# Edge stage of a graph kernel: two banks for the output products, and another order of work on ScalarE and VectorE

## The diff under test

The output products get two banks used in turn, and the hidden product is written into the bank of the transposes, whose reading by ScalarE it follows in any case; so the next transposes wait for the reading of the hidden values too. ScalarE does the cross products of a group one group later, between the next group's exponentials and its hidden values (`crossed`), with a semaphore of its own (`u_ok`) for the end of the gathered vectors' reading; `enr` and `rr` get two buffers for it. VectorE's row for a group becomes: radial product, sum 0, divisor, sum 1, weights, scalar sum, its cross products, next group's largest, sum 2, one-hot matrices, scalar part, sum 3. Before, it was: radial product, divisor, weights with the one-hot matrices in between, scalar sum, cross products, sums 0 and 1, scalar part, sum 2, largest, sum 3. The numbers of the accumulator's places are read into registers each group after the radial product, where they were read every second group before it.

```diff
...
         en = ex[:, :, 64]
-        zs, z, rz, enr = (m.sb(n, [P, GT]) for n in ("zs", "z", "rz", "enr"))
-        rr = m.sb("rr", [P, GT, 3])
+        zs, z, rz = (m.sb(n, [P, GT]) for n in ("zs", "z", "rz"))
+        enr, rr = m.sb("enr", [P, 2, GT]), m.sb("rr", [P, 2, GT, 3])
...
         ps_x = m.ps("ps_x", [P, GT * P])
-        ps_h = m.ps("ps_h", [P, GT * P])
-        ps_p = m.ps("ps_p", [P, GT * P])
+        ps_h = ps_x
+        ps_p = [m.ps(f"ps_p{i}", [P, GT * P]) for i in range(2)]
...
         four = lambda t: t[:, 0:GT * P].rearrange("p (t c) -> p t c", t=GT)
...
 
                 for g in range(NG):
                     b = g % GB
-                    wait(e, uv_ok, g - GB + 1)
+                    wait(e, u_ok, g - GB + 1)
                     wait(e, o0_ok, g - GB + 1)
                     wait(e, xt_ps, g - GB + 1)
                     for j in range(GT):
...
                     sc = ps_s[:, 0:GT * SC0].rearrange("p (t c) -> p t c", t=GT)
                     e.tensor_reduce(nm[:, :], sc, AX.X, ALU.min).then_inc(nm_ok, 1)
 
-                def weights(g, between):
+                def divisor(g):
 
                     e.wait_ge(ex_ok, g + 1)
                     wait(e, rz_ok, g)
...
                     e.wait_ge(z_ok, g + 1)
                     wait(e, m0_ok, g)
                     e.reciprocal(rz[:, :], z[:, :]).then_inc(rz_ok, 1)
+
+                def weights(g, b):
+
                     e.wait_ge(rz_ok, g + 1)
-                    wait(e, uv_ok, g)
-                    e.tensor_tensor(enr[:, :], en, rz[:, :], ALU.mult).then_inc(enr_ok, 1)
-                    between()
+                    wait(e, u_ok, g - 1)
+                    e.tensor_tensor(enr[:, b % 2, :], en, rz[:, :], ALU.mult).then_inc(enr_ok, 1)
                     e.wait_ge(enr_ok, g + 1)
-                    e.tensor_tensor(rr[:, :, :], tiles(k["r"], g * GT, GT),
-                                    enr[:, :].unsqueeze(2).to_broadcast([P, GT, 3]), ALU.mult).then_inc(rr_ok, 1)
+                    wait(e, uv_ok, g - 1)
+                    e.tensor_tensor(rr[:, b % 2, :, :], tiles(k["r"], g * GT, GT),
+                                    enr[:, b % 2, :].unsqueeze(2).to_broadcast([P, GT, 3]), ALU.mult).then_inc(rr_ok, 1)
 
                 def slot_of(g):
                     return (g % (RING // GT)) * GT
...
                     e.wait_ge(p_ps, g + 1)
                     wait(e, m0_ok, g)
                     for t in range(GT):
-                        x = e.scalar_tensor_tensor(o0[:, t, :], G[:, b % GB, t, 448:512], cols(k["s2"], g * GT + t, 1), four(ps_p)[:, t, 0:64],
+                        x = e.scalar_tensor_tensor(o0[:, t, :], G[:, b % GB, t, 448:512], cols(k["s2"], g * GT + t, 1), four(ps_p[b % 2])[:, t, 0:64],
                                                    ALU.mult, ALU.add)
                     x.then_inc(o0_ok, 1)
 
...
 
                     n = GT - UA
                     e.wait_ge(rr_ok, g + 1)
-                    e.tensor_tensor(slot_v(b)[:, UA:GT, :, :], four(ps_p)[:, UA:GT, 64:128].unsqueeze(2).to_broadcast([P, n, 3, 64]),
-                                    rr[:, UA:GT, :].unsqueeze(3).to_broadcast([P, n, 3, 64]), ALU.mult).then_inc(ud_ok, 1)
+                    e.tensor_tensor(slot_v(b)[:, UA:GT, :, :], four(ps_p[b % 2])[:, UA:GT, 64:128].unsqueeze(2).to_broadcast([P, n, 3, 64]),
+                                    rr[:, b % 2, UA:GT, :].unsqueeze(3).to_broadcast([P, n, 3, 64]), ALU.mult).then_inc(ud_ok, 1)
 
                 def hots(blk, b):
                     wait(e, sum_ps, (blk - 1) * GT)
...
                     for b in range(UN):
                         g = it * UN + b
                         fixed = isinstance(g, int)
-                        if b % 2 == 0 and not (fixed and g < 2):
-                            to = walk_values(nc, e, k, "walk_n", g - 2, 2)
-                        if not (last and b + 2 >= UN):
+                        first = fixed and g < 2
+                        more = not (last and b + 2 >= UN)
+                        if more:
                             turn(g + 2, (b + 2) % UN, it + 1 if b + 2 >= UN else it)
-                        weights(g, lambda: None if fixed and g == 0 else hots(g - 1, b - 1))
+                        to = [] if first else walk_values(nc, e, k, "walk_n", g - 2)
+
+                        def single(j):
+                            if not first:
+                                add(g - 2, j, to[j])
+                        single(0)
+                        divisor(g)
+                        single(1)
+                        weights(g, b)
                         scalar_sum(g, b)
                         turned(g, b)
-                        for j in range(GT):
-                            if j == 2:
-                                scalar_part(g)
-                            if j == 3 and not (last and b == UN - 1):
-                                largest(g + 1)
-                            if not (fixed and g < 2):
-                                add(g - 2, j, to[b % 2 * GT + j])
+                        if not (last and b == UN - 1):
+                            largest(g + 1)
+                        single(2)
+                        if not (fixed and g == 0):
+                            hots(g - 1, b - 1)
+                        scalar_part(g)
+                        single(3)
                 turn(0, 0, 0)
                 turn(1, 1, 0)
                 largest(0)
...
 
                     e.wait_ge(xr_ok, g + 1)
                     wait(e, xt_sb, g)
+                    wait(e, h_sb, g)
                     for t in range(GT):
                         x = e.transpose(ps_x[:, t * P:(t + 1) * P], G[:, b % GB, t, 0:128], k["ident"][:, :])
                     x.then_inc(xt_ps, 1)
                     if not isinstance(g, int) or g > 0:
                         products(g - 1, (b - 1) % UN)
                     e.wait_ge(xt_sb, g + 1)
-                    wait(e, h_sb, g)
                     e.matmul(ps_h[:, :], k["WH"][:, :], XT[:, b % 2, :], start=True, stop=True).then_inc(h_ps, 1)
                     between(0)
                     between(1)
...
                     x.then_inc(sc_ps, 1)
 
                 def products(g, b):
-                    wait(e, ud_ok, g)
-                    wait(e, uv_ok, g)
+                    wait(e, ud_ok, g - 1)
+                    wait(e, uv_ok, g - 1)
                     for t in range(GT):
-                        x = e.matmul(ps_p[:, t * P:(t + 1) * P], XT[:, b % 2, t * P:(t + 1) * P], k["WO"][:, :],
+                        x = e.matmul(ps_p[b % 2][:, t * P:(t + 1) * P], XT[:, b % 2, t * P:(t + 1) * P], k["WO"][:, :],
                                      start=True, stop=True)
                     x.then_inc(p_ps, 1)
 
...
 
                 def exps(g):
                     e.wait_ge(nm_ok, g + 1)
-                    wait(e, m0_ok, g)
+                    wait(e, w_ok, g)
                     wait(e, z_ok, g)
                     wait(e, enr_ok, g)
                     for t in range(GT):
...
 
                     e.wait_ge(enr_ok, g + 1)
                     for t in range(GT):
-                        e.activation(ring[:, b * GT + t, D:RW], G[:, b % GB, t, 256:448], ACT.Identity, scale=enr[:, t:t + 1])
+                        x = e.activation(ring[:, b * GT + t, D:RW], G[:, b % GB, t, 256:448], ACT.Identity, scale=enr[:, b % 2, t:t + 1])
+                    x.then_inc(u_ok, 1)
+
+                def crossed(g, b):
+
                     e.wait_ge(rr_ok, g + 1)
                     e.wait_ge(ud_ok, g + 1)
                     for t in range(UA):
                         for c in range(3):
-                            x = e.activation(slot_v(b)[:, t, c, :], four(ps_p)[:, t, 64:128], ACT.Identity, scale=rr[:, t, c:c + 1])
+                            x = e.activation(slot_v(b)[:, t, c, :], four(ps_p[b % 2])[:, t, 64:128], ACT.Identity, scale=rr[:, b % 2, t, c:c + 1])
                     x.then_inc(uv_ok, 1)
 
                 def body(it, last=False):
...
                         if not end:
                             inputs(g + 1, (b + 1) % UN)
                         exps(g)
+                        if not (isinstance(g, int) and g == 0):
+                            crossed(g - 1, (b - 1) % UN)
                         if not end:
                             hidden(g + 1, (b + 1) % UN)
                         weighted(g)
                         vectors(g, b)
+                        if end:
+                            crossed(g, b)
                 inputs(0, 0)
                 hidden(0, 0)
                 body(0)
```

More of the change, by code:

```diff
@@ L649, in edges0 @@
             "xm_ok", "xs_ok", "xr_ok", "xt_ps", "xt_sb", "h_ps", "h_sb", "p_ps", "sc_ps"))
-        nm_ok, ex_ok, z_ok, rz_ok, enr_ok, rr_ok, o0_ok, uv_ok, ud_ok, m0_ok = (S(n) for n in (
-            "nm_ok", "ex_ok", "z_ok", "rz_ok", "enr_ok", "rr_ok", "o0_ok", "uv_ok", "ud_ok", "m0_ok"))
```

(2 more changed lines are left out.)

## What the kernel has to compute

```python
s0, s1 = _lin(x0[src], x1[src], ls0, ls1)
h0, h1 = _fctp(s0, s1, sh1, t1_00, t1_11, t1_01, t1_10)
h0, h1 = _lin(h0, h1, lh0, lh1)
sc = leaky_relu(h0) @ lsc * INV_MUL
full = concatenate([sc, zeros((E, 3 * MUL))], axis=-1)
act = softmax(full, axis=-1)
o0, o1 = _fctp(h0, h1, sh1, t2_00, t2_11, t2_01, t2_10)
msgs = act * concatenate([o0, o1.reshape(E, 3 * MUL)], axis=-1)
agg = segment_sum(msgs, dst, num_segments=n)
return atom_feature + agg
```

## The kernel as it stood

| | us |
|---|---|
| median of three runs | 2143.73 (2141.93 to 2146.11) |
| the profiled execution, its own time | 2142.73 |
| span of its trace | 2141.0 |
| busy in the span: TensorE, VectorE, GpSimd, ScalarE | 1641.8, 1582.3, 1213.1, 1110.2 |
| first to last gather of the edge stage (start times) | 147.3 to 880.1 |

### Profiler output for the unedited kernel

How to read it: one execution, slowest core, us unless ns; L and a number is a source line. 1 busy time by engine, 2 the same in 40 slices (tenths; PEclk the granted TensorE clock), 3 DMA queues, 4 the chain that set the end, 5 groups by cost and what they waited for, 6 DMA issues and landing times. The chain is left out here.

```text
span 2141.0 us, 37166 instructions
## 1 busy us (share of the span) xinstructions
PE 1641.8 (77%) x8640; PEld 1328.2 (62%) x8641; DVE 1582.3 (74%) x3887; ACT 1110.2 (52%) x3875; POOL 1213.1 (57%) x1226
## 2 busy tenths in 40 slices
PE   1668889888888988846796777777777774529997
PEld 0456777777777777734355556555665553429996
DVE  4636988889888889868246999999999997522222
ACT  0127888878778888703115445444444433504443
POOL 0018877878777778400107777777777740534444
PEclk9658999999999999978798999999999997559998
DMA  2135545545445555315777666666666663338984
GB/s 89 40 123 149 148 139 142 148 136 145 138 133 142 142 148 144 79 56 167 244 262 202 191 178 175 177 180 177 172 176 181 178 165 125 113 104 204 216 209 121
DMA packets 141810, 329.46 MB, mean 154 GB/s; under 512 B 20811, under 2 KB 61804, under 8 KB 141510
## 3 DMA queue, kind: packets, MB, share of 16 engines
q0 software_dynamic: 80624, 246.10, 41.5%
q1 hardware_dynamic: 59894, 81.29, 12.4%
q10 hardware_dynamic: 1120, 0.23, 0.1%
HBM read 267.62 MB, written 61.00 MB: 153 GB/s over the span
## 5 line engine op out<-in xcount | busy, mean ns | idle before, releaser
L1279 POOL DMA_INDIRECT att_G<-vq,k_src_s x424 | 462.8, 1092 | 184.4 <-issue 114.6
L673 POOL DMA_INDIRECT edges_G<-tab,k_src_i x400 | 408.2, 1021 | 239.9 <-SPq L656 130.2
L1447 PE MATMUL att_ps_a<-att_G,k_X 128*128 128x264 f32 x848 | 218.5, 401 | 79.5 <-DVE att_G L1354 79.5
L793 PE MATMUL edges_ps_a<-edges_ring,edges_hot 128*128 x848 | 255.7, 384 | 0.3 <-DVE l_acc L747 0.3
L1408 PE MATMUL att_ps_k<-l_K,att_hotT 128*128 x848 | 210.4, 392 | 30.5 <-ACT att_hotT L1483 19.4
L1447 PEld LDWEIGHTS att_ps_a<-att_G,k_X 128*128 128x128 f32 x848 | 154.6, 192 | 122.6 <-DVE att_G L1354 97.7
L794 PE MATMUL edges_ps_a<-edges_ring,edges_hot 128*128 x848 | 208.5, 328 | 0.0
L1483 ACT ACTIVATE att_hotT<-att_ps_t 128x512 f32<-128x512 f32 x106 | 63.3, 597 | 263.1 <-PE att_ps_t L1400 263.1
L747 DVE TENSOR_TENSOR l_acc<-l_acc,edges_ps_a 128x256 f32 x424 | 175.3, 413 | 27.3 <-DVE l_acc L747 20.5
L1408 PEld LDWEIGHTS att_ps_k<-l_K,att_hotT 128*128 128x128 f32 x848 | 155.3, 193 | 60.4 <-issue 42.8
L1363 DVE TENSOR_TENSOR l_acc<-l_acc,att_ps_a 128x264 f32 x424 | 177.7, 419 | 18.2 <-DVE l_acc L1363 13.0
(11 more groups left out here) (364 smaller groups left out, 3719.8 us busy)
## 6 DMA issues: line engine op xcount, KB each, us to landing
l_acc<-in_W SPq DMA_DIRECT2D x56, 512.0 KB, 4.3
xg<-l_acc POOLq DMA_DIRECT2D x5, 3354.0 KB, 33.3
xg<-l_acc SPq DMA_DIRECT2D x3, 3354.0 KB, 24.0
l_acc<-xg SPq DMA_DIRECT2D x56, 129.0 KB, 4.0
att_G<-vq,k_src_s POOLq DMA_INDIRECT x424, 3.7
tab<-nodes_row SPq DMA_DIRECT2D x25, 256.0 KB, 2.0
edges_G<-tab,k_src_i POOLq DMA_INDIRECT x400, 3.6
vq<-qkv_row SPq DMA_DIRECT2D x25, 256.0 KB, 7.8
```

The lines of the kernel that those rows point to most:

```text
L673: e.indirect_dma_start(out=G[:, b, j, :], out_offset=None, in_=d["tab0"], in_offset=bass.IndirectOffsetOnAxis(ap=cols(k["src_i"], g * GT + ...
L793: e.matmul(ps_a[j][:, 0:D], hot[:, b % 2, j, :], cols(flat, slot, D), start=True, stop=False)
L1279: e.indirect_dma_start(out=G[:, (g % NB) * GT + j, :], out_offset=None, in_=d["vq"], in_offset=bass.IndirectOffsetOnAxis(ap=k["src_s"][:, ...
L1447: e.matmul(ps_a[s % 4][:, 0:A], hot[:, g % 12, j, :], G[:, (g % NB) * GT + j, 0:A], start=True, stop=True).then_inc(sum_ps, 1)
```

## Forecast, written ahead of the run

The prediction took a loop through VectorE, ScalarE and TensorE as the old limit, and the fullest row as the new one. Some 80 steady groups at 0.3 us less, about 24 us, gave 2120 us, between 2094 and 2142.

## On the chip

Faster: a run takes 2.7% less time than it did.

The changed kernel takes 2086.85 us (2084.38 to 2087.82, 4 runs) against 2143.4 us: a ratio of 0.9734, 95% interval 0.9722 to 0.9746.

A forecast was written before the change was run, and what follows sets the result against it.

The forecast's parts named there:

- Faster, with TensorE's and ScalarE's waits gone: Steady groups: two banks and late cross products remove waits of 0.72 us (TensorE) and 0.58 us (ScalarE); faster by over 0.2%: 0.77.
- a loop through VectorE, ScalarE and TensorE at the one bank: Steady groups: this loop sets the pace of 7.09 us a group, while each engine's own work is less.
- VectorE's own work of 6.42 us a group: VectorE's row in steady groups: 6.42 us busy plus some issue and dependency time, once the waits are gone.
- GpSimd decides whether it follows: GpSimd's row, nearly full at 7.1 us in steady groups, 6.41 at the beginning: collisions decide whether it follows.
- 0.3 us in 80 steady groups, 24 us: Steady groups: 6.8 us each, 0.3 us less, for some 80 groups, about 24 us.
- The stalls at the loops' ends stay: Loops' ends: the 0.34 us a group by which the long window's 7.43 us exceeds the steady pace stays.
- the prediction's case for a loss: GpSimd stays at 7.1 us; divisor's tie to sums adds 1 us at nine ends: 2153 us; slower by over 0.2%: 0.12.

## Review

### Why the direction was right and the size, the range and the cause were wrong

The main cause of the gain is the place of VectorE's one-hot matrices. In the kernel before they stood between the two weights, exactly where GpSimd adds up the radial product, and the two engines held each other up: GpSimd's second addition took 1.10 us where 0.73 is enough, the one-hot matrices 0.95 where 0.68 is. Moving them alone, with the one bank kept, took the kernel from 2143.4 to 2105.95 us, 37 of the 56.5 us; putting them back into the changed kernel cost 25.5 us.

- **Faster, with TensorE's and ScalarE's waits gone: right, but for another reason.** The prediction held that a loop through VectorE, ScalarE and TensorE at the one bank set the pace, from ScalarE's 0.58 us and TensorE's 0.72 us of waiting. With the two banks and the late cross products alone the kernel took 2138.12 us: both waits vanished and ScalarE waited 1.3 us a group for another result of VectorE. They were the slack behind a full row. This is the step that failed, and so the direction came out right by another route than the one forecast. With the one-hot matrices alone moved, TensorE's wait at the one bank fell from 31.0 to 17.3 us in 280 without a second bank. That move also brings VectorE's cross products forward, which shortens the loop itself; but with the one-hot matrices put back into the changed kernel neither the output products nor ScalarE's cross products had idle time ahead of them from 420 to 700 us, and the 25.5 us were lost all the same. The kernel before itself, in four groups in which the two engines did not meet (734.70 to 760.37), took 6.42 us a group with the one bank.
- **VectorE's own work of 6.42 us a group: mis-sized.** That busy time held waiting. In the stretch from 420 to 700 us the one-hot matrices took 0.95 us where they need 0.68, the weights 0.46 and 0.69 where 0.16 and 0.17 are enough (their means in the kernel that has VectorE's new row but the one bank), 1.1 us of waiting in all. After the change the same count is 0.9 us, as the first step of the divisor now takes 0.60 us instead of 0.16. In two steady groups of each kernel (647.42 to 661.58 before, 532.14 to 545.14 after) it is 1.1 us a group both times. There the waiting inside VectorE's operations only moved to others, and what fell is VectorE's idle time between operations, from 0.60 to 0.07 us a group: 0.24 had stood ahead of the radial product and 0.21 between two sums.
- **GpSimd decides whether it follows: right.** Its second addition fell from 1.10 to 0.73 us and its period from 7.1 to 6.5 us. The prediction named collisions for GpSimd, but did not look which of VectorE's operations made them, although both stood side by side in the timeline. The fullest row of all is now TensorE's, busy 6.36 of 6.49 us a group, which the prediction had at 6.33 and did not name among the limits; which of the full rows sets the 6.49 us is not shown.
- **0.3 us in 80 steady groups, 24 us: too small.** It was 0.45 us in the 78 groups outside the loops' ends (the jumps back after ten groups), 35 us.
- **The stalls at the loops' ends stay: wrong.** There are seven such ends; the prediction's case for a loss counted nine. The three groups at an end cost 4.3 us more than three groups elsewhere in the loop before (25.43 against 3 times 7.04) and 1.7 after (21.46 against 3 times 6.60): 2.6 us less at each of seven ends, 18.6 us. VectorE's stall there, its idle time ahead of the radial product, became 1.5 us shorter (4.05 to 2.58 us in the mean), but the stall alone does not give the cost: in the changed kernel with the one-hot matrices put back, four ends had stalls of 3.3 to 3.5 us at full clock, and three groups took 21.3 to 22.1 us there, as in the changed kernel. What goes with the cost is TensorE's clock. TensorE in the kernel before, behind one loop end:

```profile
696.52 1.11 PE L802 MATMUL edges_ps_x<-k_ident,edges_G 128*128 128x128 f32 x4 [1.83 <-POOL edges_G L665]
699.31 2.05 PE L822 MATMUL edges_ps_p<-l_WO,edges_XT 128*128 128x128 f32 x8 [1.67 <-ACT edges_ring L893]
701.15 1.91 PE L808 MATMUL edges_ps_h<-edges_XT,l_WH 128*128 128x512 f32 x2
```

The granted clock in that stretch (a window: us, busy times, clock, DMA share, GB/s):

```profile
696.00:703.00 7.00, 4.81 (x15) 3.40 (x16) 6.57 (x17) 4.35 (x19) 5.84 (x7) 0.53 0.50 126
```

Between idle times of 1.83 and 1.67 us TensorE's work runs at a granted clock of 0.53, mostly its lower level of 1.2 GHz: the hidden product takes 1.91 us where it takes 1.02 at full clock. In windows of 12 us behind each of the seven ends the clock was 0.72 six times and 0.86 once. The changed kernel behind a loop end:

```profile
448.85 0.66 PE L814 MATMUL edges_ps_x<-k_ident,edges_G 128*128 128x128 f32 x4 [1.34 <-POOL edges_G L665]
449.34 1.06 PE L833 MATMUL edges_ps_p<-l_WO,edges_XT 128*128 128x128 f32 x8
451.24 1.13 PE L819 MATMUL edges_ps_x<-edges_XT,l_WH 128*128 128x512 f32 x2 [0.84 <-ACT edges_XT L870]
```

```profile
446.00:458.00 12.00, 9.82 (x63) 8.45 (x62) 11.14 (x32) 9.28 (x38) 9.34 (x11) 1.00 0.48 135
```

The idle times are 1.34 and 0.84 us, the clock stays at 1.00 (behind six of seven ends; 0.86 behind one), and the hidden product takes 1.13 us. The output products follow the transposes at once here (449.34), where they waited for the cross products before. The stall and the banks both seem to count. In the four kernels with one bank, mean stalls of 4.05, 3.44, 2.97 and 2.54 us went with a lower clock behind 7, 5, 6 and 3 of seven ends; in the four with two banks, 3.89, 3.50, 3.32 and 2.58 us with 4, 3, 2 and 1. Over all of them three groups at an end cost, beyond three others, 4.3 us (one bank) and 3.3 us (two) where the clock fell, and 1.2 and 0.9 us where it stayed. No run changes the clock alone, so how much of this is the clock and how much the idle time that goes with it is not separated. What shortens the stall is in part the place of the register loads: behind the radial product instead of ahead of it, it was 0.7 us shorter in the changed kernel (3.32 to 2.58) and 0.9 us with one bank (3.44 to 2.54). The Trainium skill ("Runtime: NRT & Kernel Launch", section "Instruction fetch mechanics") says that a taken branch to code outside the prefetched window stalls the engine until it is fetched; the trace agrees in that the stalls of 2.2 to 4.6 us stand only where the loop jumps back, with nothing that the engine waited for.

The forecast of 2120 us with 2094 to 2142 was too slow by these two terms, the shorter groups and the cheaper ends. What the banks are good for was shown as well: VectorE's new row without them took 2177.66 us, 1.6% more than before; VectorE's sum ahead of the divisor waited for TensorE and the output products for ScalarE's cross products, and a group took 7.43 us. The last 19 us, from 2105.95 to 2086.85, need the banks, the new place of the sums and that of the register loads together: the changed kernel with the loads put back took 2106.81 us, and the kernel before with the one-hot matrices and the loads moved 2110.80. How the 19 us divide among the three, and why the loads gain nothing without the rest, stays open.

### What to carry to other kernels

Before a wait on a released buffer is taken for the limit, see whether the engine at the other end of it has a full row: if so, the wait only moves when the buffer is doubled, as ScalarE's did from VectorE's cross products to VectorE's largest. Compare one operation's mean duration with its shortest: a busy time of 0.95 us for work of 0.68 is waiting in disguise, and the row of the other engine at that moment names the partner. Look also for a stretch in which the old kernel runs at the new pace already: the four groups of 6.42 us stood in the trace before any change. When VectorE and GpSimd both read SBUF, place VectorE's large two-input operations where GpSimd does something else, and operations that read PSUM where it adds. In the changed kernel the one-hot matrices took 0.68 us between GpSimd's additions, and a sum that reads PSUM took 0.42 us beside one of them (534.33), as it does elsewhere. A gather is not always harmless: the first step of the divisor ended just behind one and took 0.60 us in the mean instead of 0.16.

### What the runs showed that was not expected

VectorE's stall at a loop's end was no measure of what the end cost: with stalls of 4.05 us in the mean (the kernel before) TensorE's clock fell behind all seven ends and an end cost 4.3 us, with stalls of 2.58 us (the changed kernel) it fell behind one of seven and an end cost 1.7. And a shorter stall did not always pay: with the one-hot matrices and the loads moved it was 2.54 us, as short as in the changed kernel, and yet the kernel was no faster than with the longer stall of 3.44 us (2110.80 and 2105.95 us, their intervals overlap), because the groups in between took 6.87 instead of 6.70 us.
